# Experts two batches behind the attention instead of one, in a fused attention and mixture-of-experts kernel

## The diff under test

`LAG = 2`: the experts and the end of batch `i - 2` stand beside the attention of batch `i`. There are now two iterations of attention alone (0 and 1) and two of experts alone (16 and 17), the loop covers 3 to 14, and the program has 18 iterations instead of 17. The transposes and routing logits of the other batches are spread over iterations 0 and 1, the choices are made in two halves beside iteration 1 and at its end, and the split of gate and up weights moves to iteration 1. The attention's sums go to a DRAM scratch of one place per batch, and denominators and numerators are read from it an iteration later, before instead of after the store of the newer batch. In the iterations of experts alone ScalarE makes the high part of the hidden tile (`hidden_hi`), and VectorE makes the product of tile `j + 1` ahead of the low part of tile `j`. The late masking of batch 0's high and low parts (`mask_high_part`, `mask_low_part`) goes; it is masked like every other batch. The weighting of `w_down` of the experts takes 8 operations, where it took 8 scalings and 2 splits.

```diff
--- before.py
+++ after.py
@@ -48,7 +48,8 @@
 FIRST_BY_ACT = 4
 CHUNKS = NC - 1
 W_PIECES = 4
-LOW_MASKS = (11, 12, 13, 14)
+W_SLOTS = (9, 11, 13, 15)
+LAG = 2
 
 SECTIONS = SLOTS // 2
 
@@ -74,7 +75,7 @@
             return nc.dram_tensor(name, shape, dt, kind="Internal").ap()
...
+        sums_d = scratch("sums", [NB, DV + 1, H, S])
         recip_d = scratch("recip", [H, S])
         sel_d = scratch("choices", [NB, E, S], bf16)
 
@@ -94,7 +95,7 @@
...
             def iteration(i, attend, experts, project):
-                f, n = i - 1, i + 1
-                if attend and experts:
+                p, f, n = i - 1, i - LAG, i + 1
+                one, two = (isinstance(i, int) and i == k for k in (1, 2))
+                if attend:
                     stacks(i, 1)
+                if one:
+                    sp.wait_ge(xt_ready, NB)
+                    sp.dma_start(wd_raw, w_down[:, 0:TILES - 1]).then_inc(wd_in, 16)
+                    sp.dma_start(xv[:, 0:D], w_down[:, TILES - 1]).then_inc(wd_in, 16)
+                    sp.dma_start(wo_s[:], w_o).then_inc(late_in, 16)
                 if experts:
-                    if not isinstance(f, int) or f > 0:
-                        sp.wait_ge(y_ready, f)
-                        sp.sem_inc(turns, 1)
-                    for c in range(PIECES):
-                        sp.dma_start(rows_of_piece(xres, c), piece_of(x, f, c)).then_inc(xres_in, 16)
-                    if isinstance(i, int) and i == 1:
-                        sp.wait_ge(xt_ready, NB)
-                        sp.dma_start(wd_raw, w_down[:, 0:TILES - 1]).then_inc(wd_in, 16)
-                        sp.dma_start(xv[:, 0:D], w_down[:, TILES - 1]).then_inc(wd_in, 16)
-                        sp.wait_ge(selT_ready, 1)
-                        sp.dma_start(sel_d.rearrange("(q b) e (c p) -> (b e c) q p", b=4, p=P), selT[:]).then_inc(sel_out, 16)
-                        sp.wait_ge(sel_out, 16)
-                        load_chosen(0)
-                    sp.wait_ge(raw_ready, f * NG + NG)
-                    for j in range(GROUP):
-                        sp.dma_start(sums_d[:, j * NG:(j + 1) * NG, :],
-                                     raw[32 * j:32 * j + DV + 1]).then_inc(sums_out, 16)
                     sp.wait_ge(sums_out, f * (16 * GROUP) + 16 * GROUP)
-                    sp.dma_start(den[:], sums_d[DV].rearrange("h (k s) -> (h k) s", s=S // OCT)).then_inc(den_in, 16)
+                    sp.sem_inc(turns, 1)
+                    sp.dma_start(den[:], sums_of(f)[DV].rearrange("h (k s) -> (h k) s", s=S // OCT)).then_inc(den_in, 16)
                     if not isinstance(f, int) or f > 0:
                         sp.wait_ge(num_sum, f)
-                    sp.dma_start(num[:], sums_d[0:DV].rearrange("d h s -> h d s")).then_inc(num_in, 16)
+                        sp.sem_inc(turns, 1)
+                    sp.dma_start(num[:], sums_of(f)[0:DV].rearrange("d h s -> h d s")).then_inc(num_in, 16)
+                if not isinstance(i, int) or i <= NB:
+                    sp.wait_ge(raw_ready, p * NG + NG)
+                    sp.sem_inc(turns, 1)
+                    for j in range(GROUP):
+                        sp.dma_start(sums_of(p)[:, j * NG:(j + 1) * NG, :],
+                                     raw[32 * j:32 * j + DV + 1]).then_inc(sums_out, 16)
+                if experts:
                     sp.wait_ge(recip_ready, f + 1)
                     sp.dma_start(recip_d.rearrange("h (k s) -> (h k) s", s=S // OCT), denr[:]).then_inc(recip_out, 16)
                     sp.wait_ge(recip_out, f * 16 + 16)
                     if not isinstance(f, int) or f > 0:
                         sp.wait_ge(att_ready, f)
                     sp.dma_start(rec[:], recip_d.unsqueeze(1).to_broadcast([H, DV, S])).then_inc(rec_in, 16)
...
+                    store_choices(1)
+                if experts and not (isinstance(f, int) and f == NB - 1):
                     sp.wait_ge(hid_masked, f * (TILES - 1) + TILES - 1)
                     sp.sem_inc(turns, 1)
-                    if isinstance(i, int) and i == 1:
-                        sp.wait_ge(lo_masked, TILES - 1)
-                    load_chosen(i)
+                    load_chosen(f + 1)
                 if project:
                     stacks(n, 0)
+                if one:
+                    store_choices(0)
+                    load_chosen(0)
...
             for u in range(SLOTS):
                 mask(1, u)
                 if u == 1:
                     pool.wait_ge(qk_ps, 4 * 2)
                     split_x(2, xb_hi, xb_lo, xb_hi_ready, xb_ready, 3)
-                if u in LOW_MASKS:
-                    mask_low_part(LOW_MASKS.index(u))
+                if u in W_SLOTS:
+                    split_weights(W_SLOTS.index(u))
+                if u == 17:
+                    split_x(0, xa_hi, xa_lo, xa_hi_ready, xa_ready, 1)
...
@@ -505,39 +517,72 @@
                 elif k == 5:
                     root(3)
                 elif k == 6:
+                    sums_out_of_psum(0, 1)
...
                     for b in range(8, 12):
                         last_chunk(b)
-                    act.wait_ge(w_split, W_PIECES)
-                    sums_out_of_psum(0, 1)
                 elif k == 7:
                     quad_out(1)
+                elif k == 8:
+                    logits_out(1)
                     transposed(8)
                     transposed(9)
+                    first_sigmoids()
+                elif k == 9:
+                    sums_out_of_psum(0, 2)
                     last_chunk(12)
                     last_chunk(13)
...
+            def beside_second(k):
+
+                if k == 0:
                     transposed(10)
                     transposed(11)
                     last_chunk(14)
                     last_chunk(15)
-                elif k == 8:
-                    logits_out(1)
+                elif k == 1:
+                    sums_out_of_psum(0, 3)
+                    quad_out(2)
+                elif k == 2:
+                    logits_out(2)
+                elif k == 3:
                     transposed(12)
                     transposed(13)
-                    quad_out(2)
-                    first_sigmoids()
+                    v_out(1)
+                elif k == 4:
+                    sums_out_of_psum(1, 0)
                     transposed(14)
                     transposed(15)
+                elif k == 5:
+                    qk_hi(2, 0)
+                    qk_hi(2, 1)
+                    quad_out(3)
+                elif k == 6:
+                    logits_out(3)
+                    sums_out_of_psum(1, 1)
+                elif k == 7:
+                    qk_hi(2, 2)
+                    qk_hi(2, 3)
+                elif k == 8:
+                    choices_out(0)
                 elif k == 9:
-                    logits_out(2)
-                    quad_out(3)
-                    sums_out_of_psum(0, 2)
-                    logits_out(3)
-
-            def section_of(i, attend, experts, project, k):
-
-                f, n = i - 1, i + 1
+                    sums_out_of_psum(1, 2)
+
...
+            def hidden_hi(b, j):
+
+                act.wait_ge(hid_ready, b * TILES + j + 1)
+                nc.scalar.activation(hid_hi[:, j, :], sil[:, j % 2, :], ACT.Copy).then_inc(hid_hi_ready, 1)
...
+                    if isinstance(i, int) and i == LAG:
+                        choices_out(1)
                     silu(f, 1)
                     if attend:
                         v_out(i)
+                    else:
+                        hidden_hi(f, 0)
                 elif k == 3:
                     if attend:
                         square(i, 2 * k)
-                    silu(f, 2)
-                    if attend:
+                        silu(f, 2)
                         square(i, 2 * k + 1)
-                    silu(f, 3)
+                        silu(f, 3)
+                    else:
+                        hidden_hi(f, 1)
+                        silu(f, 2)
+                        hidden_hi(f, 2)
+                        silu(f, 3)
+                        hidden_hi(f, 3)
...
             def iteration(i, attend, experts, project):
-                first, final = (isinstance(i, int) and i == k for k in (0, NB))
-                if final:
+                if isinstance(i, int) and i == NB:
                     sums_out_of_psum(i - 1, 3)
                 for k in range(SECTIONS):
-                    if first:
+                    if experts:
+                        section_of(i, attend, project, k)
+                    else:
                         square(i, 2 * k)
                         square(i, 2 * k + 1)
-                        beside_first(k)
-                    else:
-                        section_of(i, attend, experts, project, k)
+                        (beside_first, beside_second)[i](k)
...
             iteration(0, True, False, True)
+            iteration(1, True, False, True)
 
```

(258 more changed lines are left out.)

189 lines of the change are left out of this document (76 added, 113 removed).

## What the kernel has to compute

```python
xn = layernorm(x)                                   # x: [16, 512, 128]
# attention, 16 heads; q, k of 16 features, v of 8
q = feature_map(xn @ Wq); k = feature_map(xn @ Wk)  # [1, x/2, outer(x, x)/(4*sqrt(2))]
qk = tril(q @ k^T)                                  # = 0.5*(1 + (q.k/4 + 1)^2), lower triangle
att = (qk @ (xn @ Wv)) / (sum_t qk + 1e-9)
# experts: 8 of width 64, best 2 of each token, and a shared one of width 128
scores = sigmoid(xn @ gate_w.T + lb_bias)
topw, topi = top_k(scores, 2); topw = topw / (topw.sum(-1) + 1e-8)
for e in range(8):
    m = topi == e
    wmean = (topw * m).sum() / max(m.sum(), 1)      # one mean over all tokens of all batches
    out += where(m.any(-1), mlp_e(xn) * wmean, 0)   # mlp: silu(x @ gate.T) * (x @ up.T) @ down.T
out += mlp_shared(xn)
result = x + att @ Wo + out
```

## The kernel as it stood

| | before |
|---|---|
| time, median of 3 runs | 617.15 us (616.85 to 617.68) |
| time of the profiled execution | 617.29 us, span 615.6 us |
| busy: TensorE, ScalarE, VectorE, GpSimd | 94%, 73%, 68%, 39% |
| chain that ended last, by engine | PE 78%, DVE 9%, issue 7%, ACT 4%, DMA 1% |
| first and last transpose of an output batch (line 957) begin at | 118.3 us and 610.1 us |

### Its profile

How to read it: one execution, slowest core, us unless ns; L and a number is a source line. 1 busy time by engine, 2 the same in 40 slices (tenths; PEclk the granted TensorE clock), 3 DMA queues, 4 the chain that set the end, 5 groups by cost and what they waited for, 6 DMA issues and landing times.

```text
span 615.6 us, 14083 instructions
## 1 busy us (share of the span) xinstructions
PE 576.4 (94%) x4332; PEld 341.4 (55%) x4332; DVE 421.6 (68%) x770; ACT 452.1 (73%) x593; POOL 242.0 (39%) x479
## 2 busy tenths in 40 slices
PE   9768885999999999999999999999999999999983
PEld 4434463565665555565656566555556665656541
DVE  7995879575766757675757576675867576756664
ACT  6688955487878878787878787887878787887820
POOL 1353426144444344434434434434343443433500
PEclk9888979799999999999999999999999999999997
DMA  3960422465656554545556565555454555656241
GB/s 123 335 196 3 142 63 62 127 164 157 156 175 153 152 165 100 193 101 162 142 161 163 160 156 175 146 148 165 99 185 109 155 160 155 157 171 157 73 73 36
DMA packets 119586, 87.29 MB, mean 142 GB/s; under 512 B 77776, under 2 KB 88400, under 8 KB 118992
## 3 DMA queue, kind: packets, MB, share of 16 engines
q1 hardware_dynamic: 119568, 87.07, 51.7%
HBM read 27.14 MB, written 9.57 MB: 60 GB/s over the span
## 4 chain that ended last, share of the span: by engine, by line
PE 78%; DVE 9%; issue 7%; ACT 4%; DMA 1%; SPq 0%; ACTq 0%; POOL 0%; DVEq 0%; POOLq 0%
PE ps_av L1063 23%; PE ps_s L1035 15%; PE ps_x L1079 9%; PE ps_x L1015 9%; PE ps_x L1017 7%; PE ps_x L1016 7%; PE ps_x L1084 3%; PE ps_x L1096 2%; PE ps_av L976 2%; ACT sil L463 1%; ACT wts L446 1%; DMA xnT<-in_x 1%; DVE sil L738 1%; DVE hid_hi L742 1%; PE ps_x L988 1%
## 5 line engine op out<-in xcount | busy, mean ns | idle before, releaser
L446 ACT ACTIVATE wts<-ps_s 128x1024 f32<-128x1024 f32 x320 | 311.9, 1025 | 50.4 <-PE ps_s L1035 48.3
L341 POOL TENSOR_SCALAR_AFFINE_SELECT wts<-wts 128x256 f32<-128x256 f32 x256 | 129.8, 530 | 162.6 <-ACT wts L446 162.6
L1063 PE MATMUL ps_av<-wts,v_padded 128*10 128x512 f32 (+3 forms) x2048 | 151.3, 436 | 0.8 <-ACT raw_sums L453 0.8
L1035 PE MATMUL ps_s<-q_stack,k_stack 64*128 64x512 f32 (+3 forms) x1024 | 123.4, 348 | 4.6 <-ACT wts L446 2.6
L1035 PEld LDWEIGHTS ps_s<-q_stack,k_stack 64*128 64x128 f32 x1024 | 79.3, 187 | 71.2 <-issue 46.7
L337 POOL TENSOR_SCALAR_AFFINE_SELECT wts<-wts 128x256 f32<-128x256 f32 x128 | 54.8, 428 | 139.2 <-ACT wts L446 138.6
L1063 PEld LDWEIGHTS ps_av<-wts,v_padded 128*10 128x10 f32 x2048 | 50.9, 92 | 88.5 <-issue 81.8
L1015 PE MATMUL ps_x<-xa_hi,w_hi 128*128 128x512 f32 x176 | 78.3, 445 | 4.9 <-DVE cum L893 3.3
L453 ACT ACTIVATE raw_sums<-ps_av 128x512 f32<-128x512 f32 x64 | 38.3, 599 | 58.7 <-PE ps_av L1063 57.6
L727 DVE TENSOR_TENSOR sil<-sil,chosen 128x512 f32<-128x512 f32 x60 | 44.6, 743 | 47.3 <-ACT sil L463 47.3
L1017 PE MATMUL ps_x<-xa_lo,w_hi 128*128 128x512 f32 x176 | 70.0, 398 | 0.0
(11 more groups left out here) (155 smaller groups left out, 656.6 us busy)
## 6 DMA issues: line engine op xcount, KB each, us to landing
q_stack<-qk_parts SPq DMA_DIRECT2D x96, 256.0 KB, 2.5
k_stack<-qk_parts SPq DMA_DIRECT2D x96, 256.0 KB, 2.7
chosen<-choices SPq DMA_DIRECT2D x32, 256.0 KB, 4.4
sums<-raw_sums SPq DMA_DIRECT2D x64, 72.0 KB
xres<-in_x SPq DMA_DIRECT2D x64, 64.0 KB, 2.2
num<-sums SPq DMA_DIRECT2D x16, 256.0 KB, 3.4
rec<-recip SPq DMA_DIRECT2D x16, 256.0 KB, 3.5
out<-y SPq DMA_DIRECT2D x64, 64.0 KB, 1.9
```

The lines of the kernel that those rows point to most:

```text
L341: nc.gpsimd.affine_select(out=v, in_=v, pattern=[[0, 2], [1, P]], **keep).then_inc(masked, 1)
L446: nc.scalar.activation(wts[:, g % 2, j, :], ps_s[:, u % 2, :], ACT.Square, bias=1.0, scale=0.25).then_inc(squares_ready, 1)
L1035: last = nc.tensor.matmul(ps_s[:, u % 2, a * S + lo:a * S + lo + S - key * P], k_st[rows, 2 * g + k, key * P:(key + 1) * P], q_st[rows, 2 ...
L1063: last = nc.tensor.matmul(ps_av[32 * j:32 * j + VCOLS, key * P:S], vp[:, key, g * GROUP + j, :], w, start=(n == 0), stop=(n == 3))
```

## A guess before measuring

TensorE was taken to bound the loop, ScalarE iteration 1 and VectorE's chain the tail. Nothing from the loop, 18 us gained at the front and 16 us lost at the tail gave 2 us gained: 614.8 us, range 608.5 to 621.

## Measured

New time over old: 1.012, so slower.

| | before | after |
|---|---|---|
| time, median | 617.01 us (616.85 to 617.68) | 625.21 us (621.94 to 625.71) |
| profiled execution: time, span | 617.29 us, 615.6 us | 625.71 us, 623.3 us |
| busy: TensorE, ScalarE, VectorE, GpSimd | 94%, 73%, 68%, 39% | 93%, 73%, 67%, 40% |
| chain that ended last | PE 78%, DVE 9%, issue 7%, ACT 4%, DMA 1% | PE 76%, ACT 8%, issue 6%, DVE 6%, DMA 2% |

The changed kernel is slower by 1.2%: the ratio is 1.012, with a 95% interval of 1.0084 to 1.0155. The time lies above the stated range.

A forecast was written before the change was run, and what follows sets the result against it.

The forecast's parts named there:

- nothing in the loop: Steady iterations: TensorE is the bound, 32.94 of 33.1 us busy, its work unchanged, so no gain expected.
- 18 us gained at the front: Iterations 0 to 2: 118.5 us instead of 136.6 for the same three batches of attention.
- 16 us lost at the tail: Tail: 19 us added by a further iteration of experts alone, less 2.8 us saved.
- 19 us for a further iteration of experts alone: Tail: about 19 us from one iteration of experts alone to the next, bound by VectorE's chain.
- 2.8 us for a shorter chain in the last one: Last iteration: 2.8 us saved, with the denominators early.
- VectorE's chain: Tail: claimed bound of an iteration of experts alone; before, 16.3 us from first masked product to attention's quotient.
- foretold were 13.5: Last iteration: 13.5 us estimated with early denominators, against 16.3 us before from first masked product to quotient.
- 44.5, 35 and 39 us for iterations 0, 1 and 2: Front: expected lengths of the first three iterations after the change, 118.5 us instead of 136.6.
- 6.5 were foretold: Iteration 0: from about 51 to 44.5 us, with about 6.6 us of ScalarE's transposes and copies moved on.
- the 35 us of iteration 1: Front: ScalarE is the bound, with 20 squares at 1.0 us and some 14 us of copies.
- the 39 foretold: Iteration 2: 33.1 us plus 6 us of waits for the mean weights.
- The forecast's strongest way to a slower end: Front: ScalarE and TensorE wait for each other, or clock stays 0.8; iterations 1 and 2 take 6 us more, 621 us.

## Review

### Why the prediction was wrong: the front gained 8.6 us and not 18, chiefly behind one wait on SyncE

The prediction was 614.8 us, a small gain, added up from nothing in the loop, 18 us gained at the front and 16 us lost at the tail (the 2 us from these terms would give 615.1; the difference has no weight). Measured were 625.21 us against 617.01 before.

**The loop.** It said that the loop gains nothing, since TensorE bounds it. Right: 33.49 us per iteration after, 33.47 before, and 0.36 us in thirteen iterations. (Its 33.1 us for one iteration was read from a window 0.4 us too short, which changes nothing here.)

**The tail.** It counted 19 us for a further iteration of experts alone, less 2.8 us for a shorter chain in the last one: 16 us lost. Right in size: from the transpose of the output in iteration 15 to the end it took 47.62 us instead of 31.70, 15.9 us more. The reason, VectorE's chain, was right for most of it: in the last iteration the stretch from the first product to the quotient was 13.4 us, foretold were 13.5. But the output product did not follow the quotient there, as it had before: the quotient was done at 615.11 us and TensorE's down projection only at 617.01 us. With the store below put early, and the product of silu and choices then left out in these two iterations, which is VectorE's work alone, another 5.3 us went in the profile and 4.5 us in the medians, which TensorE's unchanged matmuls would not have given back. With the early store and without the last of these iterations the span fell by 21.0 us, 18.8 us of it in the tail, and 18.8 us also lie between the transposes of the last two output batches in the changed kernel (599.13 and 617.91 us).

**The front, the step that failed.** The forecast took 44.5, 35 and 39 us for iterations 0, 1 and 2 and called ScalarE the bound of iteration 1, 18 us gained. By the transpose of the output in iteration 2, at 143.36 us instead of 151.94, it was 8.6 us. Each iteration can be timed by the end of the copy of the attention's third sums. In the changed kernel these ended at 60.6, 102.5 and 146.3 us, in the kernel before at 68.4, 121.2 and 154.7 us:

| one execution each | end of iteration 0 | iteration 1, granted clock | iteration 2, granted clock |
|---|---|---|---|
| kernel before | 68.4 us | 52.8 us, 0.84 | 33.5 us, 1.00 |
| changed kernel | 60.6 us | 41.9 us, 0.88 | 43.7 us, 0.92 |
| only the three loads behind the store | 60.7 us | 42.4 us, 0.88 | 42.2 us, 0.96 |
| store ahead of the wait | 60.9 us | 33.5 us, 0.95 | 43.7 us, 0.92 |
| the same, without the product with the choices in the tail | 60.7 us | 32.0 us, 1.00 | 40.8 us, 1.00 |
| the same, without the last iteration | 60.4 us | 32.0 us, 1.00 | 43.4 us, 0.92 |

Iteration 0 gained 7.8 us where 6.5 were foretold. The term that failed is the 35 us of iteration 1: it took 6.9 us more, and without the wait described here 1.5 to 3 us less than foretold. The forecast asked what the engines have to do and left out in which order the engine that issues the DMAs does it. In iteration 1 SyncE waits for the last of the 16 transposes before it loads `w_down`, and only after that does it store the attention's sums of batch 0; the change had put the last transposes into the middle of that same iteration. The store was issued at 78.1 us, although its data lay ready at 67.3 us, and ScalarE, which needs the buffer, stood still for 8.35 us (0.72 us with the store ahead of the wait). TensorE stood still behind it for 7.7 us, until the copies of the last transposes, which come after that wait in ScalarE's program, freed the bank of the next projection.

A second term was mis-sized: iteration 2 took 4.7 us more than the 39 foretold. That isn't the wait, for it took 43.4 and 43.7 us in two executions without it. In all three the granted clock was 0.92. At 1.00 it took 40.8 us, so some 2.9 of the 4.7 us go with the clock, and why 1.8 us are left at full clock was not looked into.

The main cause of the measured outcome is that wait, on top of a tail that by itself cost 15.9 us. With the store ahead of the wait, and nothing else changed, the kernel took 613.45 us (ratio to the kernel before 0.9942, interval 0.9917 to 0.9967). With the wait in place and only the three loads moved behind the store it still took 623.73 us. So the front of 18 us gained was there to be had: in three profiles with the store put first it was 16.8, 19.0 and 21.3 us by the transpose of iteration 2. That 613.45 us is so near the predicted 614.8 is in part luck: iteration 1 then took 1.5 to 3 us less than foretold and iteration 2 took 1.8 to 4.7 us more.

That ScalarE cannot go round a copy that waits, and do the squares behind it, is seen in the trace: no square runs from 74.95 to 84.74 us, though TensorE had written scores by 77.3 us. The Trainium skill has it as a rule, in "PSUM — Partial Sum Buffer", section "Engine vs sequencer instructions": the queues of ScalarE, VectorE and GpSimd are strictly first in, first out. The trace agrees.

**The clock.** The forecast's strongest way to a slower end was a low clock and mutual waits in iteration 1, 621 us. A part of that came, and in iteration 1 together with the wait: the granted clock from 80 to 100 us was 0.74 in the changed kernel and 0.79 with only the loads moved, and 0.91, 1.00 and 1.00 in three executions with the store ahead of the wait. 0.74 is a mixture of the two levels, 1.2 and 2.4 GHz, and TensorE had been busy for only 4.03 of the 10.3 us before 83.3 us. The Trainium skill's "TensorE: Matmul & The Clock Gate", Part 1, says that the chip sets the clock by how busy TensorE has been, and the fall after the standstill agrees with it. The store put ahead of the wait gave back 11.8 us by the medians and 8.3 us between the two profiled spans. Its profiled execution was the slowest of ten, which spread over 6.4 us: five took 614.4 to 617.7 us at a granted clock of 0.978 to 0.980 over the span, and five 611.3 to 612.5 us at 0.983 to 0.988. So time and clock go together; how much of the 11.8 us is ScalarE's wait itself and how much the clock was not separated.

**The range.** The range of 608.5 to 621 us was too narrow, because it was made of uncertainties in the work of engines alone. A wait ordered by another engine's program is not a few per cent of a term; it is there or it isn't.

### What to carry to other kernels

When work is moved to another iteration, follow each semaphore that it raises to every engine that waits for it, the one that issues the DMAs too, and look at what stands behind that wait in the same program. Here a wait that only loads needed, and these not soon, stood ahead of a store that frees a buffer, and it cost what the buffer's next writer then stood still. And a deeper pipeline has a price that can be read beforehand: one more iteration of the trailing stage alone, at its chain's length (18.8 us here, with TensorE busy for 15.4 us of it) and not at its share of the bounding engine's time.

### What the runs showed of the hardware

One and the same front (the first three iterations, with the store ahead of the wait) ran at different granted clocks in different executions. In the three windows of 20 us from 80 to 140 us they were 0.91, 0.91 and 0.92 in one, 1.00, 0.86 and 0.97 in a second, and 1.00 in all three in a third. The same point of the program was reached at 135.18, 132.97 and 130.68 us. In a front like this one a difference of 4 us between two single executions is thus no evidence on an edit; the 11.8 us between the medians with and without the late store are.
